# Making the shifted copy of v on GpSimd, from v in SBUF, in a layer of attention and feed-forward on 8 cores

**Trace summary.** One profiled execution on the slowest core, in us unless ns is written; L12 is line 12 of the kernel. 1 busy time (PEld: TensorE's weight loads), 2 busy tenths in 40 slices (PEclk: granted clock), 3 DMA queues, 4 the chain that ended last, 5 costly groups with the idle time before them and its releaser, 6 DMA issues.

```text
span 2216.8 us, 59951 instructions; the slowest of 8 cores (2189.4 to 2216.8 us)
## 1 busy us (share of the span) xinstructions
PE 2061.2 (93%) x20753; PEld 1101.9 (50%) x21120; DVE 1661.3 (75%) x3405; ACT 1273.3 (57%) x3176; POOL 206.2 (9%) x281
## 2 busy tenths in 40 slices
PE   3898988889999999989989999999999999999997
PEld 1444544445555555545434445555555555555543
DVE  4455887769998998888444348998899899889823
ACT  2245765656776776664323157777777677677510
POOL 1000011010001000000121100000000000000025
PEclk9999999999999999999999999999999999999999
DMA  8897599986456546576899665636454364545678
GB/s 200 208 190 160 132 226 221 229 187 200 131 146 179 170 130 178 152 173 167 265 313 271 205 165 142 205 119 178 139 163 139 112 207 119 158 149 150 157 225 273
DMA packets 161925, 400.80 MB, mean 181 GB/s; under 512 B 52384, under 2 KB 69024, under 8 KB 159904
## 3 DMA queue, kind: packets, MB, share of 16 engines
q1 hardware_dynamic: 139776, 317.24, 48.5%
q0 software_dynamic: 13696, 52.44, 12.9%
q10 hardware_dynamic: 8160, 27.27, 3.9%
HBM read 329.76 MB, written 109.05 MB: 198 GB/s over the span
## 4 chain that ended last, share of the span: by engine, by line
PE 78%; DMA 12%; issue 4%; DVE 3%; SPq 1%; ACT 1%; POOL 0%; DVEq 0%; ACTq 0%; POOLq 0%
PE ps_xy L1879 25%; PE ps_xy L1897 14%; PE ps_s L1755 7%; PE ps_pm L1826 6%; PE ps_s L1637 4%; PE ps_xy L1660 4%; PE ps_pm L1786 4%; PE ps_xy L1637 3%; DMA kD<-pool 3%; DMA pool<-wguT 2%; PE ps_s L1602 2%; DMA pool<-x 2%; DMA scr_gu<-pool 1%; PE ps_pm L1796 1%; PE ps_pm L1755 1%
## 5 line engine op out<-in xcount | busy, mean ns | idle before, releaser
L1879 PE MATMUL ps_xy<-pool 128*128 128x512 bf16 x2880 | 750.2, 381 | 38.0 <-DMA pool<-wguT 16.9
L1075 ACT ACTIVATE pool<-ps_s,nm 128x1024 bf16<-128x1024 f32 (+5 forms) x512 | 485.3, 949 | 177.3 <-DVE nm L1358 172.8
L1358 DVE TENSOR_REDUCE nm<-ps_s 128x1 f32<-128x1024 f32 (+5 forms) x512 | 514.5, 1011 | 92.4 <-PE ps_s L1755 91.2
L1879 PEld LDWEIGHTS ps_xy<-pool 128*128 128x128 bf16 x3072 | 282.7, 98 | 326.1 <-issue 56.2
L1897 PE MATMUL ps_xy<-pool 128*128 128x512 bf16 x1452 | 367.2, 381 | 16.7 <-DMA pool<-wdT 6.9
L1462 DVE TENSOR_TENSOR pool<-pool 128x1024 bf16<-128x1024 bf16 (+7 forms) x768 | 370.3, 527 | 8.6 <-PE ps_pm L1826 5.9
L1755 PE MATMUL ps_s<-pool 128*128 128x512 bf16 (+3 forms) x930 | 247.0, 350 | 8.2 <-ACT pool L1075 6.0
L1897 PEld LDWEIGHTS ps_xy<-pool 128*128 128x128 bf16 x1536 | 141.9, 98 | 161.9 <-issue 21.7
L1826 PEld LDWEIGHTS ps_pm<-pool 128*128 128x128 bf16 x4352 | 163.8, 98 | 59.3 <-issue 1.1
L1060 ACT ACTIVATE pool<-ps_s,nm 128x128 bf16<-128x128 f32 x512 | 180.2, 379 | 14.3 <-PE ps_pm L1786 14.1
L1637 PE MATMUL ps_s<-pool 128*128 128x512 bf16 x673 | 160.8, 394 | 18.9 <-DVE pool L1285 11.6
(11 more groups left out here) (122 smaller groups left out, 2392.8 us busy)
## 6 DMA issues: line engine op xcount, KB each, us to landing
pool<-scr_gu SPq DMA_DIRECT2D x168, 512.0 KB, 4.1
pool<-scr_wd SPq DMA_DIRECT2D x56, 768.0 KB, 7.0
pool<-qtD SPq DMA_DIRECT2D x64, 256.0 KB, 7.2
pool<-x SPq DMA_DIRECT2D x64, 256.0 KB, 9.7
out<-pool ACTq DMA_DIRECT2D x62, 256.0 KB, 6.7
pool<-wguT POOLq DMA_DIRECT2D x24, 512.0 KB, 12.2
scr_gu<-pool SPq DMA_DIRECT2D x24, 512.0 KB, 11.1
pool<-x ACTq DMA_DIRECT2D x20, 512.0 KB, 11.4
```

The costliest lines, as they stand in the source:

```text
L1075: a.activation(out=self.E[:, e0:e0 + w], in_=self.ring[sl][:, 0:w], func=AF.Exp, bias=self.nm[hp][:, j:j + 1], accum_out=self.acc[hp][:, j ...
L1358: ch.did(v.tensor_reduce(out=self.nm[n % 2][:, j:j + 1], in_=self.ring[sl][:, 0:w], axis=AXX, op=ALU.max, negate=True), s["mx"], NPC * n + ...
L1879: mm = t.matmul(self.ps_x if part == 0 else self.ps_y, self.wgu[U % NWG][:, 1024 * part + 128 * dc:1024 * part + 128 * dc + 128], self.xb[ ...
```

**Timings so far.**

| | before |
|---|---|
| time, median of 3 runs | 2212.11 us |
| lowest of them | 2209.97 us |
| profiled execution: its own time / span of its slowest core | 2218.3 / 2216.8 us |
| spans of the 8 cores | 2189.4 to 2216.8 us |
| TensorE matmul busy | 2061.2 us (93%) |
| VectorE busy | 1661.3 us (75%) |
| ScalarE busy | 1273.3 us (57%) |
| GpSimd busy | 206.2 us (9%) |
| DMA moved | 400.80 MB, mean 181 GB/s |
| chain of waits: TensorE / DMA / issue / VectorE | 78% / 12% / 4% / 3% |

**Task.**

```python
xn  = layernorm(x)
q, k, v = (xn @ W.T).reshape(b, L, 16, 64)                    # 16 heads
# local attention: a segment of 64 tokens sees itself and the segment before it
out_t = softmax(where(causal & (dblk == 0 | dblk == 1), scores, -inf)) @ v
# full causal softmax -> decayed sums per segment -> weights w of each segment
kv  = einsum('bhrs,bshd,bshe->brhde', w, k, v)
out_lin = einsum('brlhd,brhde->bhrle', q, kv)
y   = tw * out_t + (1 - tw) * out_lin
out = x + (y @ Wc.T) * silu(ffn(xn))                          # ffn: gate, up, down; 3072 hidden
```

**Modification.** GpSimd makes `vsh` from `v`, with two copies of 64 partitions for each pair of heads, 32 in all: 2048 elements wide for the lower half, and 1920, shifted by 128, for the upper. The two loads of `vsh` from `vD` are gone, and `lk` counts two loads in place of four. A semaphore `vs` counts the copies; `pe_y` waits for both before the first `y` of a head. The copies stand in GpSimd's program at tick 60 of step 1 for the first pair and at tick 110 of steps 2, 4, ... 14 for the others.

```diff
+                if i == 1 and tick == 60:
+                    self.pool_vsh(g, b, 0)
+                if tick == 110 and 2 <= i < 16 and i % 2 == 0:
+                    self.pool_vsh(g, b, i)
...
+    def pool_vsh(self, g, b, i):
+        s = self.sem
+        n, p = b * H + i, i // 2
+        if i >= 4:
+            g.wait_ge(s["y"], 2 * (n - 2))
+        g.wait_ge(s["lk%d" % (p % 2)], 32 * (b * 4 + p // 2 + 1))
+        g.tensor_copy(out=self.vsh[p % 2][0:64, :], in_=self.v[p % 2][0:64, :]).then_inc(s["vs"], 1)
+        g.tensor_copy(out=self.vsh[p % 2][64:128, 128:L],
+                      in_=self.v[p % 2][64:128, 0:L - 128]).then_inc(s["vs"], 1)
...
         sy.dma_start(out=self.v[p % 2], in_=self.vD[b, p]).then_inc(s["lk%d" % (p % 2)], 16)
-        sy.dma_start(out=self.vsh[p % 2][0:64, :], in_=self.vD[b, p][0:64, :]).then_inc(s["lk%d" % (p % 2)], 16)
-        sy.dma_start(out=self.vsh[p % 2][64:128, 128:L],
-                     in_=self.vD[b, p][64:128, 0:L - 128]).then_inc(s["lk%d" % (p % 2)], 16)
...
-                v.wait_ge(s["lk%d" % (p % 2)], 64 * ((m // H) * 4 + p // 2 + 1))
+                v.wait_ge(s["lk%d" % (p % 2)], 32 * ((m // H) * 4 + p // 2 + 1))
...
-            t.wait_ge(s["lk%d" % (p % 2)], 64 * (b * 4 + p // 2 + 1))
+            t.wait_ge(s["lk%d" % (p % 2)], 32 * (b * 4 + p // 2 + 1))
...
         if jp == 1:
+            t.wait_ge(s["vs"], 2 * (8 * b + p + 1))
             t.wait_ge(s["lt%d" % (m % 2)], 32 * (8 * b + (m % H) // 2 + 1))
```

More of the change, by code:

```diff
@@ L228, in __init__ @@
         self._alloc_psum()
-        names = ["const", "su_a", "su_v", "su_p", "vself", "aself", "pself",
+        names = ["const", "su_a", "su_v", "su_p", "vself", "aself", "vs",
                  "wv", "wvr", "wst", "wc", "cl", "cs0", "cs1", "cs2", "cs3", "cd0", "cd1", "cd2", "cd3",
```

**Predicted.** The prediction took TensorE to set the pace in the main stages, where the change acts. From 2212 us it subtracted 2 us for removed loads and added 1 us for copies: 2211 us, range 2198 to 2229.

**Outcome.** Slower: a run takes 1.0% more time than it did.

| | before | after |
|---|---|---|
| time, median of 5 runs | 2214.14 us | 2235.19 us |
| lowest | 2209.97 us | 2229.04 us |
| ratio after / before, 95% interval | | 1.0102 [1.0081, 1.0123] |
| spans of the 8 cores in the profiled execution | 2189.4 to 2216.8 us | 2207.8 to 2227.5 us |
| first to last `y` of the first sequence, 8 cores | 781.7 to 796.4 us, mean 788.9 | 787.6 to 799.8 us, mean 793.9 |

The kernel is 1.0% slower, about 21 us by the medians.

The account below looks back on a forecast made before the run.

Parts of the forecast that it names:

- TensorE sets the pace of the main stages: Main stages: TensorE busy 754.3 of 770 us in the second sequence's stretch, 563.3 of 600 in the first's.
- no wait hangs on the removed loads: Main stages: the 32 removed `vsh` loads, 7.9 MB, land over half a step before their data is needed.
- The 2 us of gain in the first sequence: First sequence, where TensorE waits 16.9 us for `wguT`: less DMA traffic was counted as 2 us of gain.
- "about 12 us" to their landing: Removed `vsh` loads: they land within about 12 us, against a main-stage step of 43 us or somewhat more.
- a copy takes 1.8 to 4.7 us: GpSimd, main stages: 0.88 to 2.3 ns per element of a partition, so a pair of copies takes 4 to 9 us.
- the wait for the copies is free: Wait on `vs` before a pair's `y`: costs nothing, since `y` comes about 150 ticks later.
- the copies can hold up VectorE's products of two SBUF operands: VectorE, main stages: GpSimd copies that read SBUF can block these products, 685 ns each; no run had shown it.
- most of a delay is absorbed: VectorE, second sequence: 80 us spare in 770, some 10 us per pair, leaving 1 us of loss.
- The rival: VectorE and TensorE stand still through all 32 copies: 61 us, ending at 2273 us; slower in any way had chance 0.03.

**Why the prediction was wrong.**

The prediction was 2211 us, 2198 to 2229, as good as no change; the kernel became 1.0% slower, 2235.19 us. The main cause: each GpSimd copy holds up VectorE's instructions that have two SBUF operands and meet it, and up to half of what VectorE loses reaches TensorE. VectorE's busy time rose from 1661.3 to 1695.9 us, and TensorE's waits for three of VectorE's results by 17.3 us on the slowest core, 10.2 to 17.5 us core by core. With a fill of the same shapes and nearly the same time in place of the copies (1.80 for 1.92 us), all else left, the loss was gone: ratio to the kernel before 1.0012 [0.9999, 1.0024], and those waits 3.4 to 4.9 us on the eight cores against 13.7 to 21.0 with the copies and 3.5 to 3.7 before.

- **That TensorE sets the pace of the main stages, with 16 and 37 us idle in their stretches: right.** The second sequence's stretch still holds 755.8 us of matmuls; it grew because TensorE stood still in it.
- **That no wait hangs on the removed loads: borne out as far as the runs go.** With the fill, which takes the loads away and costs VectorE only 2.3 us, the second sequence's main stage is the 744.4 to 744.6 us that seven of eight cores had before. The 2 us of gain in the first sequence can't be seen: its main stage spreads from core to core, over 782 to 796 us before and 777 to 791 with the fill, and whether the loads give back some microseconds there stays open. (The loads are 8.1 MB and not 7.9, and the "about 12 us" to their landing was a median, with 17.8 us the longest; neither bears on the outcome.)
- **That a copy takes 1.8 to 4.7 us: right**, at the lower bound: 1.9 us, 0.92 ns per element of a partition.
- **That the wait for the copies is free because `y` comes 150 ticks later: right but for one pair.** For the first pair of the first sequence, the copies stand in GpSimd's list behind a load of feed-forward weights that waits for the end of v's projection; TensorE waits 3.3 us for them.
- **That the copies can hold up VectorE's products of two SBUF operands: right. That "most of a delay is absorbed", 1 us of loss: wrong, and this is the step that failed.** The loss was 34.6 us of VectorE's time, of which 17.3 us reached TensorE on the slowest core. The argument set 4 to 9 us of copies per pair against 10 us of spare VectorE time per pair. But an average of spare time says nothing of the place. VectorE works its list in order, and the hold-up came whole, at one moment 2.7 us (two products 3.65 us instead of 0.95), just ahead of the instruction that frees a PSUM bank for the feed-forward matmuls; there VectorE had no time to spare, and TensorE waited 1.95 us for it.
- **The rival, 61 us if VectorE stood still through every copy and TensorE with it,** had the right mechanism at too high a price: VectorE lost 34.6 us, since a copy that meets a reduction from PSUM costs it nothing.

What decides is which instructions a copy meets and what waits behind them. The same copies, moved to where VectorE has two short instructions on the way to the next sums, cost 0.8% (1.0082 [1.0064, 1.0099]): those of 0.17 and 0.21 us lasted 1.81 and 1.70 us, and TensorE waited 15.6 us in all. Moved again, into 4.3 us of reductions and of combinations with one PSUM operand, they left the second sequence's main stage at 746.0 to 746.2 us (744.4 to 746.0 before, 752.0 to 756.2 with the change) and the kernel 0.14% above the one before by two times against four, though VectorE still lost 18.6 us, most of it at an instruction behind which TensorE was not waiting.

The Trainium skill, SBUF — State Buffer, "Who interferes with whom", says that a VectorE instruction with two SBUF inputs contends with a GpSimd instruction that reads SBUF and not with one that only writes it. The Trainium skill, SBUF — State Buffer, "Summary: rules for kernel authors", says of such a pair that the second to issue blocks fully until the first finishes. The runs agree with both: the products took 399.7 us beside copies and 370.0 beside fills, and a 0.17 us instruction lasted 1.81 us beside a copy of 1.89.

Of the some 22 us that the ratio makes, 8.8 are in the second sequence's main stage (mean of 8 cores), 5.0 in the first's, where the cores differ among themselves by more than that, and 3.3 in the first pair's wait. The remaining 5 are not found in the profiled executions, whose mean span differs by 15.1 us, and stay open.

**What to carry to other kernels.**

Work given to an idle GpSimd is not free if it reads SBUF: list the VectorE instructions with two SBUF operands that it can meet, and for each ask what waits directly behind it, in place of setting the copies' time against VectorE's mean idle time. A short instruction is caught as badly as a long one, since it waits for the rest of the copy, so the copy is put where VectorE works from PSUM, behind a semaphore that VectorE itself counts up there. A copy released by a DMA's landing comes where that landing falls in the step, here at two places in turn in the second sequence, and meets the same instructions there again and again.

**What the runs showed of the hardware.**

- The hold-up depends on the operands, not on the length: 0.17 us became 1.81 us beside a copy of 1.89 us, while a reduction from PSUM of 0.82 us and combinations with one PSUM operand of 0.69 us that began during the same kind of copy kept their length.
- A GpSimd fill of 64x2048 bf16 takes 1.80 us, a copy 1.92 us on average: nearly the same occupation, with the kernel 0.1% against 1.0% slower.
- The fill was not wholly without effect: VectorE's group of 512 multiplications by a per-partition scalar (one SBUF operand and the scalar) took 88.5 to 91.4 us on the eight cores beside fills, above 90 on five of them, and 88.7 to 88.9 before; beside the copies 88.5 to 92.3.
